# VectorE's order in a two-layer kernel: second head's first maxima ahead of the last query low part, and the context's split ahead of a low part

## What was changed

In the query stage's last slot VectorE takes the maxima of head 1's rough tiles 0 and 1 ahead of the last `q_low`; they stood at the head of `step(0, 0, first=True)`. In the head steps of first chunks that have a pair, `context_low` stands ahead of `p_low(h, par, 1)`, and stood behind it. The order in second chunks' steps is the same.

```diff
                     for u in range(NU):
-                        if not last:
+                        if not last and not (first and u == 0):
                             for j in units(u):
                                 row_max(h + 1, 1 - par, j)
                         if c and not last and u == NU - 2:
                             join_max(h + 1, 1 - par)
+                        if pair is not None and not c and u == 2:
+                            context_low(pair)
                         if u >= 1:
                             p_low(h, par, u - 1)
...
-                        if pair is not None and u == (1 if c else 2):
+                        if pair is not None and c and u == 1:
                             context_low(pair)
...
                 for i in range(18):
                     if i < 16:
                         rope_sin(i)
+                    if i == 17:
+                        for j in units(0):
+                            row_max(1, 1, j)
                     if i >= 2:
                         q_low(i - 2)
```

## What the kernel has to compute

```python
q = (x @ wq).reshape(B, T, H, QKD)            # H 16, QKD 192 = 128 + 64 rotary
kv_latent = rms_norm(kvc[..., :KVR], kv_norm_w)
...
att = jnp.einsum('bhqd,bhkd->bhqk', qf, k) * scale
att = att + causal[None, None]
att = jax.nn.softmax(att.astype(jnp.float32), axis=-1).astype(x.dtype)
y = jnp.einsum('bhqk,bhkd->bhqd', att, v)
return y.transpose(0, 2, 1, 3).reshape(B, T, H * VD) @ wo
```

## Where the time went without the edit

| | |
|---|---|
| median of 3 runs | 989.21 us (986.32 to 990.12) |
| profiled execution | 994.3 us, span 992.5 us |
| PE busy | 924.0 us, 93% |
| DVE (VectorE) busy | 766.3 us, 77% |
| ACT (ScalarE) busy | 559.7 us, 56% |
| POOL (GpSimd) busy | 291.8 us, 29% |
| chain that ended last | PE 74%, DVE 13%, ACT 5%, issue 4% |

### Its profile

One profiled execution on the slowest core, in us unless ns is written; L12 is line 12 of the kernel. 1 busy time (PEld: TensorE's weight loads), 2 busy tenths in 40 slices (PEclk: granted clock), 3 DMA queues, 4 the chain that ended last, 5 costly groups with the idle time before them and its releaser, 6 DMA issues.

```text
span 992.5 us, 24418 instructions
## 1 busy us (share of the span) xinstructions
PE 924.0 (93%) x8883; PEld 617.8 (62%) x9001; DVE 766.3 (77%) x1638; ACT 559.7 (56%) x1122; POOL 291.8 (29%) x376
## 2 busy tenths in 40 slices
PE   4797899999999989999999999999899998999998
PEld 2356466776575656666665746677665655666666
DVE  3766757887787679998977776788778578999993
ACT  1352335777433458787873434677632356878783
POOL 1421018554000652222220005755101172222221
PEclk9697999999999999999999999999999999999999
DMA  9404000000010000000000000000000000000000
GB/s 332 171 0 149 1 2 1 3 0 1 1 41 4 1 2 1 1 0 0 0 2 1 22 22 1 2 1 0 1 1 23 1 1 2 1 0 0 0 1 22
DMA packets 12581, 20.18 MB, mean 20 GB/s; under 512 B 1708, under 2 KB 10908, under 8 KB 12004
## 3 DMA queue, kind: packets, MB, share of 16 engines
q1 hardware_dynamic: 11716, 17.84, 5.2%
q10 hardware_dynamic: 800, 1.45, 0.4%
HBM read 17.19 MB, written 2.10 MB: 19 GB/s over the span
## 4 chain that ended last, share of the span: by engine, by line
PE 74%; DVE 13%; ACT 5%; issue 4%; POOL 1%; DMA 1%; DVEq 0%; ACTq 0%; POOLq 0%
PE ps L1295 6%; PE ps L1296 6%; PE ps L1651 6%; PE ps L1294 6%; PE ps L1652 5%; PE ps L1630 5%; PE ps L1650 5%; PE ps L1669 4%; PE ps L1687 3%; PE ps L1686 3%; PE ps L1688 3%; PE ps L1594 3%; PE ps L1406 2%; PE ps L1374 2%; PE ps L1360 2%
## 5 line engine op out<-in xcount | busy, mean ns | idle before, releaser
L701 ACT ACTIVATE arena<-ps 128x512 bf16<-128x512 f32 (+1 forms) x352 | 183.3, 521 | 94.1 <-PE ps L1669 71.1
L1154 DVE TENSOR_TENSOR arena<-ps,arena 128x512 bf16<-128x512 f32 (+1 forms) x352 | 204.4, 589 | 26.7 <-ACT ps L702 24.9
L1140 DVE TENSOR_REDUCE pm<-ps 128x1 f32<-128x512 f32 (+3 forms) x384 | 206.0, 550 | 24.4 <-PE ps L1630 11.0
L702 ACT ACTIVATE ps<-ps 128x512 f32<-128x512 f32 (+1 forms) x352 | 182.8, 519 | 0.0
L1686 PE MATMUL ps<-LAT,arena 128*128 128x65 bf16 x1152 | 141.6, 193 | 3.2 <-DVE arena L1154 2.4
L1687 PE MATMUL ps<-LAT,arena 128*128 128x64 bf16 x1152 | 142.3, 195 | 0.0
L1688 PE MATMUL ps<-LAT,arena 128*128 128x65 bf16 x1152 | 140.7, 191 | 0.0
L1651 PE MATMUL ps<-arena,KTH 128*128 (+4 forms) x384 | 125.0, 326 | 1.9
L1652 PE MATMUL ps<-arena,KTL 128*128 (+4 forms) x384 | 123.4, 326 | 0.0
L1686 PEld LDWEIGHTS ps<-LAT,arena 128*128 128x128 bf16 x1152 | 109.0, 96 | 17.7 <-DVE arena L1154 3.8
L1687 PEld LDWEIGHTS ps<-LAT,arena 128*128 128x128 bf16 x1152 | 107.9, 97 | 17.7
(11 more groups left out here) (261 smaller groups left out, 2171.2 us busy)
## 6 DMA issues: line engine op xcount, KB each, us to landing
xg<-x_dram SPq DMA_DIRECT2D x4, 512.0 KB, 4.0
arena<-wg_dram SPq DMA_DIRECT2D x1, 2048.0 KB, 13.4
arena<-wqT_dram SPq DMA_DIRECT2D x1, 2048.0 KB, 10.7
arena<-wo_dram SPq DMA_DIRECT2D x1, 2048.0 KB, 9.3
out_dram<-xg SPq DMA_DIRECT2D x4, 512.0 KB, 3.0
arena<-wgu_dram SPq DMA_DIRECT2D x1, 1376.0 KB, 13.5
const<-const_dram ACTq DMA_DIRECT2D x1, 1088.0 KB, 12.7
arena<-wl_dram SPq DMA_DIRECT2D x1, 1024.0 KB, 16.6
```

The costliest lines, as they stand in the source:

```text
L701: nc.scalar.activation(PH[:, p, cols], s, ACT.Exp)
L702: nc.scalar.activation(s, s, ACT.Exp).then_inc(S["ph_ready"], 1)
L1140: v.tensor_reduce(pm[:, par, at:at + 1], ps[:, bank, 0:w], AX.X, ALU.max, negate=True) \
L1154: v.tensor_tensor(PL[:, p, cols], ps[:, score_bank(c, u), cols], PH[:, p, cols], ALU.subtract) \
```

## A guess before measuring

TensorE, 93% busy, was taken as the bound. The split's 4.0 us plus the maxima's 2.5 us, less 0.8 us for new waits, gave 5.7 us: 989.2 to 983.5 us, range 980.5 to 987.5 us.

## Timing with the edit

Run time went down by 0.59%.

The changed kernel takes 982.76 us (median of 7 runs, 980.46 to 984.70), the kernel before 986.48 us (median of 7 runs, 985.78 to 995.35). The ratio on record is 0.9941, 95% interval 0.9920 to 0.9962: faster by 0.6%, 3.7 to 7.9 us. It isn't the quotient of the two medians, which is 0.9962 (3.7 us); the two means are 988.47 and 982.57 us, 5.9 us apart.

What follows compares the result with a forecast made beforehand.

Steps and rivals of the forecast that it cites:

- The maxima ahead of the last query low part: At the first head, TensorE's waits shrink: 0.75 us per second chunk, 0.5 us per first chunk, twice each, 2.5 us.
- the wait that the forecast left standing: In second chunks, later scores still need the bank the last query low part frees; only 0.75 of 1.14 us counted.
- GpSimd's tiles of the maxima: In first chunks these were to gate the next head, so only 0.5 of the 1.00 us wait was counted.
- The split ahead of the second unit's low part: In first chunks' head steps, the split fills VectorE's 0.43 us idle time and maxima start sooner: 4.0 us, at most 4.6.
- 6 head steps with a split: Count of steps gaining in each of the 2 first chunks: 12 x 0.38 = 4.6 us at most.
- the whole 0.38 us should go: In first chunks' head steps, TensorE's entire idle time ahead of the rough score, waiting for two maxima, was to vanish.
- The 0.8 us given back for new waits: Allowance for waits appearing behind the moves, taken off the 6.5 us sum to leave 5.7 us.
- The other side: Split waits for ScalarE's copy, delaying low part and next head 0.7 us in 12 steps: 995 us; slower by over 0.5%: 0.03.

## Review

### Why the prediction was right, and where its terms were off

The main cause: TensorE sets the pace of this attention and was waiting for banks whose row maxima stood in VectorE's list behind an instruction that was itself waiting, or behind one that could have run earlier. Moving two instructions of that list into VectorE's idle time took waits off TensorE, with the same work done (VectorE busy 766.3 and 766.0 us). The kernel went from 986.48 to 982.76 us (ratio 0.9941, interval 0.9920 to 0.9962). The stages that the change touches lost 5.74 us. With only the context's low part (the split) moved ahead, the profiled execution lost 3.1 us behind its setup, apart from one drop of TensorE's clock; with only the second head's first maxima moved ahead of the last query low part it lost 2.5 us.

- **The time.** Forecast: 983.5 us, 5.7 us less than 989.2. Measured: 982.76 us, and 5.74 us less by the stages. That the two agree so closely is in part luck. The terms below the 5.7 us partly cancelled, and the kernel before, 989.2 us by three runs, had a median of 986.48 us by seven, so that the medians are only 3.7 us apart (the means 5.9 us).
- **The maxima ahead of the last query low part, forecast 2.5 us.** Right in mechanism, a little small. The four stretches from the 14th query low part to the first head's context lost 0.53, 0.81, 0.57 and 0.82 us, 2.73 in all. In second chunks the wait that the forecast left standing was there: of 1.14 us, 0.32 us came back as a wait for the bank that the query low part frees. With only the first of the two maxima moved, the stages took the same time to 0.02 us (9.52 to 9.54 and 17.84 us), so the whole effect is the release of one bank. In first chunks I had named GpSimd's tiles of the maxima as what holds the next head. They cost TensorE 0.29 us there after the change; the larger wait left, 0.75 us, is again for a maximum in VectorE's list, behind a low part that waits for ScalarE's exponential. All waits there together fell from 1.60 to 1.07 us. The size (0.5 us each) held, its reason only in part.
- **The split ahead of the second unit's low part, forecast 4.0 us of at most 4.6.** Right in mechanism, too large: 1.94 + 1.21 = 3.15 us. Two steps of it failed. First the count: I took 6 head steps with a split (paired steps) per first chunk, though the waits listed before were five. The sixth split lies in the second last head step, and the last step makes no rough scores, so no wait stood behind it. In the first batch ScalarE's context copies show five long intervals of 4.50 us, each of which became 4.11 to 4.13, and behind the sixth split one with no change (3.62 and 3.61 us). Five waits of 0.39 us make the 1.94. Second, "the whole 0.38 us should go" held in the first batch's chunk alone. In the second batch's, four of the five long intervals fell only to 4.21 to 4.25 us and the first of the five nearly not at all (4.54 to 4.46 us).
- **What is behind the second shortfall.** After the change the split follows a short maximum closely. It starts 0.33 us after that maximum's start in the first batch (195.82 to 196.15) and 0.44 us in the second (653.25 to 653.69), and once VectorE stood idle 0.39 us with no releaser but issue. The split's address in the loop is worked out by two register instructions in VectorE's queue (99 and 40 ns) between maximum and split. When the split stood behind a 0.69 us low part, they were over long before (661.7 and 661.8 for a split at 662.2). After the change the split starts 0.1 us behind the second of them each time. That one ran 0.13 us behind the first at 196.1 us, 0.25 us behind it at 653.6 us and 0.5 us behind it at 645.0 us. Why it comes later in the second batch isn't shown; with the split moved one head step later, to the odd one, both batches took 60.5 us.

The split's row at the second batch's first pair, after the change:

```profile
644.39 0.29 DVE L1140 TENSOR_REDUCE pm<-ps 128x1 f32<-128x128 f32 x1 [0.33 <-PE ps L1638]
645.07 0.69 DVE L1165 TENSOR_TENSOR arena<-ps,arena 128x512 f32 x1 [0.39 <-issue]
```

- **How much there was to win.** The 0.38 us that the profile lists as TensorE's idle time understates the wait: from the maxima's matmul to the rough score it was 1.13 us behind a step with a split before (202.18 to 203.31) and 0.58 us behind one without (641.33 to 641.91), so 0.55 us. After the change it is 0.74 us, so 0.16 are left (the split takes 0.68 us and the idle time it fills was 0.43). The listed idle time counts from a modelled end of the matmul before, and leaves out a short rest like this. With the split one head step later, TensorE turns the next context (653.57 us there) between the maxima's matmul (652.98) and the rough score (654.04). That is 1.06 us with 0.47 us of turning in it, so 0.59 us without, and no wait is left. Two heads then took 8.31 us instead of 8.50, and the head steps of both first chunks 4.1 us less than before instead of 3.15.
- **The 0.8 us given back for new waits.** 0.14 us were lost in the first batch's second chunk, behind its first head, and 0.15 us with the maxima moved alone too. The new wait of 0.32 us was already in the terms. The allowance covered the oversized split, for another reason than the one I gave.
- **The other side.** The feared case, a split that waits for ScalarE's copy and holds the low part, didn't come. In the first chunks' loops VectorE waited for no such copy: in the first batch one copy ended at 195.14 us (194.55 + 0.59), 1.0 us before the split at 196.15, and in the second batch the one for the split at 645.07 us ended at 643.71.

The Trainium skill, "PSUM — Partial Sum Buffer", section "Engine vs sequencer instructions", says that VectorE's queue is strictly first in, first out. The trace agrees: in the second chunk before, both banks of head 1's first rough scores were full by 357.6 us, and their maxima ran at 361.40 us, behind a query low part that waited 2.83 us.

### What to carry to other kernels

When the busiest engine waits for another that isn't full, look at what stands ahead of the awaited instruction in the other's list: if it idles there for some third engine, put work whose input is ready into that idle time, and the awaited instruction ahead of the one that waits. Count only those steps in which the busiest engine really has something to wait for behind the move; the last steps of a pipeline often have none. The gain of one step is at most the smaller of the idle time filled and the whole wait behind it (here 0.43 and 0.55 us, and 0.39 us were won), and start-to-start times against a step without the wait give that wait better than the listed idle time.

### What the runs showed of the hardware that was not expected

With the split alone moved, TensorE's clock fell once in the middle of the kernel. It had just been idle for 1.90 us, until 350.16 us, at the end of the second chunk's query stage, as it is in the kernel before and the changed one (1.89 us), and the stage took 19.47 instead of 18.65 us. The granted clock of that kernel, by stretches of its profile:

```profile
340.00:350.00 10.00, 8.16 (x48) 4.69 (x47) 7.26 (x18) 4.56 (x9) 6.71 (x9) 1.00 0.01 4
350.00:355.00 5.00, 4.16 (x16) 1.76 (x17) 2.78 (x5) 1.76 (x4) 2.44 (x4) 0.66 0.00 0
355.00:365.00 10.00, 9.36 (x121) 6.06 (x121) 8.77 (x18) 7.89 (x18) 2.04 (x2) 1.00 0.01 2
```

and its timeline there:

```profile
353.64 0.63 PE L1653 MATMUL ps<-arena,KTH 128*128 128x512 bf16 x1
354.06 0.60 PE L1654 MATMUL ps<-arena,KTL 128*128 128x512 bf16 x1
...
354.49 0.39 PE L1671 MATMUL ps<-maxd,onesb 128*128 128x512 bf16 x1
354.71 0.27 PE L1632 MATMUL ps<-KTH,arena 128*128 128x256 bf16 x1
```

From 351.08 us on matmuls of 512 columns started 0.40 to 0.43 us apart, instead of 0.22 as again from 354.49 us on, that is at 1.2 GHz and not at 2.4. The Trainium skill, "TensorE: Matmul & The Clock Gate", section "Wait — 56ns, not 53.3ns?", has 426.7 ns against 215.7 ns from start to start for this width, and the trace agrees with both. One such episode cost 0.82 us here, as much as the change wins at that place. In the other five profiles the same idle time of 1.89 to 1.90 us passed and the granted clock stayed at 1.00. Why it fell in the one isn't shown.
